# Token shift of the MLP by three on-chip transfers in place of transposes and shifted copies

## The chip, the core and the metric

One core of a Trainium2 chip runs the whole program. The metric is device time in microseconds (us): 1885.98 us before, the median of three runs (1883.88 to 1886.82). Engines are named as the profile names them: PE is TensorE's matmuls, PEld its weight loads, DVE is VectorE, ACT ScalarE, POOL GpSimd, SP the queue that issues the transfers.

## What is computed

Sixteen sequences of 512 tokens by 128 features pass through a normalised state-space block (SSD) and then a two-layer transformer with local attention; at the end of each layer stands the MLP. The part of the reference that the change touches, for one sequence `x` of a layer:

```python
t1, t2 = jnp.split(x, 2, axis=-1)                     # shift_token
t2 = jnp.pad(t2, ((0, 0), (1, 0), (0, 0)))[:, :-1]    # second half of the features: one token later
h = jnp.concatenate([t1, t2], axis=-1)
h = (h - h.mean(-1)) / jnp.sqrt(h.var(-1) + 1e-05) * lg + lb
a, g = jnp.split(h @ w1 + b1, 2, axis=-1)
x = x + (a * gelu(g)) @ w2 + b2
```

So features 0 to 63 of a token stay, and features 64 to 127 come from the token before; the first token gets zeros. All data is float32.

## The kernel before

The 16 sequences are worked on in pairs, slot z = 0 and z = 1. Every piece of work is a *step* (`turn_hn`, `ln_stats`, ...) with a slot and a layer, and each step belongs to one engine. A pass of the main loop runs the list `PASS` of all steps of a pair, with the pair's stages overlapped across passes. The table `ORDER` lists the steps of a pass in one sequence; every engine walks the same sequence and issues its own steps in that order, waiting on semaphores that count finished steps. So an engine that waits in one step issues nothing of what stands behind it. The loop runs 8 times; before it runs a short list `FIRST`, after it `LAST`, which is one MLP and its output with nothing beside it. There are 33 MLPs: 4 in each pass and the one of `LAST`. In the order in which a pass reaches them they are called here **A** (slot 1, layer 1, of the pair before), **B** (slot 0, layer 0), **C** (slot 1, layer 0) and **D** (slot 0, layer 1).

A tile of one sequence is [128, 4, 128]: token 128 m + p stands in partition p, block m. A shift by one token is a shift by one partition. Before, the MLP turned the tile twice for it: `x_turn` (PE, L559) transposes the residual stream `xres` into PSUM tile `pM`, features on partitions; `x_lo` (ACT, L774) copies features 0 to 63 to `hM` as they are, `x_hi` (DVE, L932) copies features 64 to 127 one column to the right; `turn_h` (PE, L566) transposes back into `pM`. Then `ln_stats` (DVE, L943 and L947) takes mean and variance from PSUM, `ln_rstd` (POOL, L1153 and L1154) the reciprocal root, `ln_apply` (DVE, L958) writes the normalised rows `hn`, and `turn_hn` (PE, L571) transposes those for the matrix products `up_g`, `up_a` and `down`.

The step that starts an MLP's chain is `wo_add` (DVE, L1075): it adds the last block of the attention's output to `xres`. Beside the chain run the attention of the other slot, the projections of the next (`proj`, `rope`, `qk_sum`, `turn_q`, `turn_k`) and the SSD steps (`turn_xn`, `ssd_proj`, `ct_evac`, `dt_abs`, `decay`, `ssd_g`, `ssd_seg`).

SP issues every transfer, in the same sequence: `v_shift` and `v_next` move halves of the attention's values from `v_odd` to `v_even` within the on-chip buffer, 64 partitions of 2 KB each; `load` and `store` move a whole tile from and to memory; all weights come in once at the start. `pv` (PE, L714) reads `v_even`.

Of the kernel before, what the change touches and what calls it, by code (L numbers as in the profile page):

```python
# [30 lines left out]
P = 128  # L31
D = 128
# [67 lines left out]
def mlp_steps(z, layer):  # L100

    s = [(n, z, layer, 0) for n in ("x_turn", "x_lo", "x_hi", "resid_bias", "turn_h")]
    s += ln_steps(z, layer, "h")
    s += [(n, z, layer, 0) for n in ("turn_hn", "ln_affine")]
    s += [(n, z, layer, j) for j in range(CHUNKS) for n in ("up_g", "gelu", "up_a", "gate")]
    return s + [("down", z, layer, 0), ("resid", z, layer, 0)]
# [32 lines left out]
def beside(one, other):  # L139
# [57 lines left out]
def build(nc, x, w_xproj, dt_bias, a_log, d_skip, wqkv, q_scale, k_scale, wo, ln_g, ln_b, w1, b1, w2, b2, const, out):  # L197
# [9 lines left out]
    with ctx:  # L207
# [45 lines left out]
        hM = sb("hM", [P, T])  # L253
# [60 lines left out]
        def semaphore(name):  # L314
            return ctx.enter_context(nc.semaphore(name))
# [45 lines left out]
        s_turn_h = semaphore("s_turn_h")  # L361
# [7 lines left out]
        s_x_turn = semaphore("s_x_turn")  # L369
        s_x_lo = semaphore("s_x_lo")  # L370
        s_x_hi = semaphore("s_x_hi")
        s_turn_xn = semaphore("s_turn_xn")
        s_v_evac = semaphore("s_v_evac")
        s_v_next = semaphore("s_v_next")
        s_v_shift = semaphore("s_v_shift")
# [63 lines left out]
        def _(sp):  # L439
# [30 lines left out]
            def section(count):  # L470
                for name, z, layer, arg, n in count.steps():
# [13 lines left out]
                    elif name == "load":  # L485
# [3 lines left out]
                        if count.first:  # L489
                            load(0, 2)  # L490
                        else:
                            load(z, (2 * count.section + (2 if z == 0 else 1)) % SEQS)
                    elif name == "store":
# [11 lines left out]
                if count.first:  # L505
# [4 lines left out]
                    sp.sem_inc(s_hold, 1)  # L510
                    sp.sem_inc(s_v_shift, 16 * count.rest("v_shift"))
# [21 lines left out]
        def _(pe):  # L533
            mm, turn = nc.tensor.matmul, nc.tensor.transpose

            def section(count):
                for name, z, layer, arg, n in count.steps():
# [16 lines left out]
                    elif name == "x_turn":  # L554

                        pe.wait_ge(s_wo_add, count.nth("wo_add", 4 * MLP_PHASE[z, layer]))
                        pe.wait_ge(s_resid, count.so_far("resid"))
                        for m in range(BLK):
                            last = turn(pM[:, 0, m * P:(m + 1) * P], xres[z][:, m, :], ident)  # L559
                        last.then_inc(s_x_turn, 1)  # L560
                    elif name == "turn_h":
                        pe.wait_ge(s_x_lo, count.so_far("x_lo"))
                        pe.wait_ge(s_x_hi, count.so_far("x_hi"))
                        pe.wait_ge(s_gate, count.so_far("gate"))
                        for m in range(BLK):
                            last = turn(pM[:, 1, m * P:(m + 1) * P], hM[:, m * P:(m + 1) * P], ident)  # L566
# [681 lines left out]
```

## Time and profile before

| | |
|---|---|
| median of three runs | 1885.98 us |
| profiled execution, its own time | 1882.83 us |
| its span, first to last instruction | 1880.9 us |
| PE busy | 1641.9 us, 87% of the span |
| DVE, ACT, POOL busy | 1307.9, 1254.7, 974.4 us |
| granted TensorE clock, mean | 0.97 |
| one pass of the loop | about 218 us, 8 of them |

The page of the profile is one execution. A busy time is the time in which an engine had an instruction of the program under way; the rest is waiting, and the profile names for each wait the engine that ended it. A timeline row joins instructions of one line that follow each other: its start, the time to the end of the last, and in square brackets the idle time before. The view by stretch sums each engine's busy time between two times, with the granted clock (1.00 is 2.4 GHz, 0.50 is 1.2 GHz), the mean busy share of the 16 DMA engines and what they moved.

### The profile page before, as it was taken

How to read it: one execution, taken by the hardware profiler on the slowest of the kernel's cores; microseconds unless marked ns; L12 is line 12 of the kernel's file. 1: busy time of each engine (PE TensorE's matmuls, PEld its weight loads, DVE VectorE, ACT ScalarE, POOL GpSimd, SP SyncE). 2: the span in 40 equal slices, each digit the busy share in tenths (PEclk: the TensorE clock that was granted, in tenths of full speed). 3: DMA queues.
4: the chain of work that ended last, by engine and by line, in shares of the span. 5: the costliest groups of instructions: out<-in, count | busy, mean ns of one | idle time of the engine just before them, and what ended most of it. 6: DMA issues, size and time to landing. Idle time of an engine off the chain costs nothing.

```text
span 1880.9 us, 48750 instructions
## 1 busy us (share of the span) xinstructions
PE 1641.9 (87%) x15711; PEld 1126.7 (60%) x15711; DVE 1307.9 (70%) x3310; ACT 1254.7 (67%) x3772; POOL 974.4 (52%) x1024
## 2 busy tenths in 40 slices
PE   3569988999979999899979999799998999799995
PEld 2347655666657666576556666576665766566663
DVE  3546777677767778567767777667775677677784
ACT  1258666877668677676668676686677766686763
POOL 1553566336644385435663466534854356544663
PEclk9779999999999999999999999999999999999998
DMA  3000111001110001101110001101101011100101
GB/s 106 23 16 10 27 26 34 16 13 29 26 31 16 24 22 26 28 10 27 30 31 19 18 21 26 31 16 26 27 18 31 10 29 24 31 21 20 22 23 27
DMA packets 43958, 47.62 MB, mean 25 GB/s; under 512 B 7746, under 2 KB 28268, under 8 KB 43692
## 3 DMA queue, kind: packets, MB, share of 16 engines
q1 hardware_dynamic: 43692, 44.20, 9.8%
q8 instruction: 151, 2.47, 0.6%
q14 instruction: 115, 0.94, 0.2%
HBM read 9.45 MB, written 4.46 MB: 7 GB/s over the span
## 4 chain that ended last, share of the span: by engine, by line
PE 48%; issue 17%; POOL 14%; DVE 13%; ACT 6%; POOLq 0%; DVEq 0%; SPq 0%; ACTq 0%; DMA 0%
PE pQ L604 8%; PE pO L714 5%; PE pO L727 4%; PE pQ L612 3%; PE pT L701 3%; POOL rot L1192 3%; PE pM L578 3%; PE pS L693 3%; PE pT L722 3%; PE pM L591 2%; POOL y L1171 2%; POOL rot L1201 2%; PE pM L585 2%; PE pQ L621 2%; DVE rs L1005 2%
## 5 line engine op out<-in xcount | busy, mean ns | idle before, releaser
L1192 POOL TENSOR_TENSOR rot<-rot,rs 128x512 f32<-128x512 f32 x264 | 334.9, 1271 | 315.7 <-DVE rs L1005 315.5
L1201 POOL TENSOR_TENSOR rot<-rot,rnorm 128x512 f32<-128x512 f32 x264 | 272.1, 1043 | 281.5 <-ACT rnorm L823 278.3
L865 ACT ACTIVATE probs<-pS,nmx 128x128 f32<-128x128 f32 x1024 | 361.4, 380 | 1.0 <-DVE nmx L1057 0.2
L604 PE MATMUL pQ<-wqkv_s,hT 128*128 128x512 f32 x528 | 279.3, 632 | 7.9 <-ACT qT L774 4.0
L1057 DVE TENSOR_REDUCE nmx<-pS 128x4 f32<-128x512 f32 x256 | 169.5, 683 | 101.4 <-PE pS L693 100.6
L1002 DVE TENSOR_TENSOR rot<-pQ,tab_c 128x512 f32<-128x512 f32 x264 | 180.7, 684 | 79.7 <-ACT sq L817 77.7
L865 ACT ACTIVATION_READ_ACCUMULATOR probs<-pS,nmx 128x1 f32 x1024 | 226.4, 221 | 0.0
L817 ACT ACTIVATE sq<-pQ 128x512 f32<-128x512 f32 x264 | 158.9, 602 | 98.4 <-PE pQ L604 97.2
L774 ACT ACTIVATE probsT<-pT 128x512 f32<-128x512 f32 x256 | 152.9, 597 | 84.1 <-PE pT L701 84.1
L1005 DVE TENSOR_TENSOR rs<-pQ,tab_s 128x256 f32<-128x256 f32 x528 | 196.7, 414 | 0.0
L714 PEld LDWEIGHTS pO<-v_even,probsT 128*64 128x64 f32 x2048 | 128.9, 138 | 68.6 <-issue 67.4
L701 PEld LDWEIGHTS pT<-cst,probs 128*128 128x128 f32 x1024 | 116.3, 141 | 87.2 <-issue 68.6
L714 PE MATMUL pO<-v_even,probsT 128*64 128x64 f32 x2048 | 145.0, 224 | 22.6 <-ACT probsT L774 14.5
L612 PE MATMUL pQ<-wqkv_s,hT 128*128 128x512 f32 x264 | 140.2, 613 | 25.7 <-DVE rs L1005 25.7
L701 PE MATMUL pT<-cst,probs 128*128 128x128 f32 x1024 | 159.5, 278 | 3.0 <-issue 2.2
L1011 DVE TENSOR_REDUCE ss<-sq 128x16 f32<-128x1024 f32 x132 | 159.7, 1210 | 1.7 <-issue 1.4
L693 PE MATMUL pS<-kT,qT 64*64 64x128 f32 x4096 | 142.2, 277 | 8.4 <-issue 8.4
L714 PE MATMUL pO<-v_odd,probsT 128*64 128x64 f32 x2048 | 146.6, 225 | 0.0
L727 PEld LDWEIGHTS pO<-wo_s,oT 128*128 128x128 f32 x1024 | 125.5, 191 | 32.0 <-ACT oT L774 23.9
L727 PE MATMUL pO<-wo_s,oT 128*128 128x128 f32 x1024 | 138.9, 279 | 5.9 <-ACT oT L774 5.9
L693 PEld LDWEIGHTS pS<-kT,qT 64*64 64x64 f32 x4096 | 125.8, 137 | 20.0 <-issue 11.7
L604 PEld LDWEIGHTS pQ<-wqkv_s,hT 128*128 128x128 f32 x528 | 89.5, 196 | 72.0 <-issue 67.4
(133 smaller groups left out, 3291.4 us busy)
## 6 DMA issues: line engine op xcount, KB each, us to landing
v_even<-v_odd SPq DMA_DIRECT2D x231, 128.0 KB, 2.2
xin<-in_L_attn_x_dram SPq DMA_DIRECT2D x19, 256.0 KB, 3.0
out_dram<-outb SPq DMA_DIRECT2D x17, 256.0 KB, 2.4
wqkv_s<-in_L_ffn_wqkv_dram SPq DMA_DIRECT2D x2, 768.0 KB
cst<-const_dram SPq DMA_DIRECT2D x1, 960.0 KB, 4.6
w_s<-in_L_ffn_w_dram SPq DMA_DIRECT2D x2, 341.0 KB
wo_s<-in_L_ffn_wo_dram SPq DMA_DIRECT2D x2, 256.0 KB
w_s<-in_L_ffn_w_dram SPq DMA_DIRECT2D x4, 64.0 KB
```

The lines of the kernel that those rows point to most:

```text
L604: mm(pQ[:, a, :], hT[:, m * P:(m + 1) * P], wqkv_s[:, layer, a * INNER:(a + 1) * INNER], start=True, stop=True).then_inc(s_proj, 1)
L612: mm(pQ[:, a, :], hT[:, m * P:(m + 1) * P], wqkv_s[:, layer, 2 * INNER:3 * INNER], start=True, stop=True).then_inc(s_proj_v, 1)
L693: last = mm(pS[a:a + WIN, g, h * P:(h + 1) * P], qT[z][r:r + DH, h, lo:lo + WIN], keys, start=False, stop=h == 3, skip_group_check=True)
L701: last = turn(pT[:, h * P:(h + 1) * P], probs[:, (n - 1) % 2, h, :], ident)
L714: last = mm(pO[row:row + WIN, (2 * c + g) * DH:(2 * c + g + 1) * DH], probsT[:, g, c, row:row + WIN], values[:, m, 2 * c + g, :], start=Tr ...
L727: last = mm(pO[:, 0:D], oT[:, c, :], wo_s[:, layer, c, :], start=c == 0, stop=c == 3)
L865: last = activation(probs[:, (n - 1) % 2, h, :], pS[:, (n - 1) % 2, h * P:(h + 1) * P], ACT.Exp, bias=nmx[:, (n - 1) % 2, h:h + 1], accum_ ...
L1002: v.tensor_tensor(c, x, tab_c[:, layer, m, a, :].unsqueeze(1).to_broadcast([P, HEADS, DH]), ALU.mult)
L1005: last = v.tensor_tensor(o[:, :, lo:lo + hf], x[:, :, other:other + hf], table, ALU.mult)
L1057: v.tensor_reduce(nmx[:, (n - 1) % 2, :], pS[:, (n - 1) % 2, :].rearrange("p (h j) -> p h j", h=4), AX.X, ALU.max, negate=True).then_inc(s ...
L1192: g.tensor_tensor(rot[:, slot, a, :], rot[:, slot, a, :], rs[:, slot, a, :], ALU.add).then_inc(s_rope_add, 1)
L1201: g.tensor_tensor(x, x, scale, ALU.mult).then_inc(s_qk_scale, 1)
```

## The change

The steps `x_turn`, `x_lo`, `x_hi` and `turn_h` go, with the tile `hM`. In their place comes one SP step, `h_shift`: three transfers from `xres` to a new tile `hs` that holds the shifted rows, tokens on partitions. The first moves features 64 to 127 of partitions 0 to 126 one partition on, the second features 0 to 63 as they are, the third the last partition's rows into partition 0 of the next block. `ln_stats` and `ln_apply` read `hs` in place of PSUM. The table `ORDER` is a new one for all engines (`PASS` has 12 steps fewer).

```diff
 def mlp_steps(z, layer):
-    s = [(n, z, layer, 0) for n in ("x_turn", "x_lo", "x_hi", "resid_bias", "turn_h")]
+    s = [(n, z, layer, 0) for n in ("h_shift", "resid_bias")]
     s += ln_steps(z, layer, "h")
...
 ORDER = [
-    0, 289, 394, 395, 1, 396, 286, 3, 2, 397, 288, 398, 401, 287, 4, 399, 402, 5, 290, 291, 405, 6, 406, 407,
+    286, 0, 1, 382, 383, 2, 384, 385, 386, 3, 5, 4, 288, 387, 389, 390, 395, 11, 6, 393, 289, 12, 290, 397, 7,
...
-        hM = sb("hM", [P, T])
+        hs = sb("hs", [P, BLK, D])
...
+                    elif name == "h_shift":
+
+                        sp.wait_ge(s_h_shift, 48 * count.nth("h_shift", n - 1))
+                        sp.sem_inc(s_hold, 1)
+                        sp.wait_ge(s_wo_add, count.nth("wo_add", 4 * MLP_PHASE[z, layer]))
+                        sp.sem_inc(s_hold, 1)
+                        sp.wait_ge(s_ln_apply, count.so_far("ln_apply"))
+                        half = D // 2
+                        sp.dma_start(hs[1:P, :, half:D], xres[z][0:P - 1, :, half:D]).then_inc(s_h_shift, 16)
+                        sp.dma_start(hs[:, :, 0:half], xres[z][:, :, 0:half]).then_inc(s_h_shift, 16)
+                        sp.dma_start(hs[0:1, 1:BLK, half:D], xres[z][P - 1:P, 0:BLK - 1, half:D]).then_inc(s_h_shift, 16)
...
-                    elif name == "x_turn":
-
-                        pe.wait_ge(s_wo_add, count.nth("wo_add", 4 * MLP_PHASE[z, layer]))
-                        pe.wait_ge(s_resid, count.so_far("resid"))
-                        for m in range(BLK):
-                            last = turn(pM[:, 0, m * P:(m + 1) * P], xres[z][:, m, :], ident)
-                        last.then_inc(s_x_turn, 1)
-                    elif name == "turn_h":
-                        pe.wait_ge(s_x_lo, count.so_far("x_lo"))
-                        pe.wait_ge(s_x_hi, count.so_far("x_hi"))
-                        pe.wait_ge(s_gate, count.so_far("gate"))
-                        for m in range(BLK):
-                            last = turn(pM[:, 1, m * P:(m + 1) * P], hM[:, m * P:(m + 1) * P], ident)
-                        last.then_inc(s_turn_h, 1)
                     elif name == "turn_hn":
                         pe.wait_ge(s_ln_apply, count.so_far("ln_apply"))
+                        pe.wait_ge(s_resid, count.so_far("resid"))
...
-                    elif name == "x_lo":
-                        act.wait_ge(s_x_turn, count.so_far("x_turn"))
-                        copy(hM[0:D // 2, :], pM[0:D // 2, 0, :]).then_inc(s_x_lo, 1)
...
-                    elif name == "x_hi":
-                        dve.wait_ge(s_x_turn, count.so_far("x_turn"))
-                        v.tensor_copy(hM[D // 2:D, 1:T],
-                                      pM[D // 2:D, 0, 0:T - 1]).then_inc(s_x_hi, 1)
...
                         if kind == "h":
-                            dve.wait_ge(s_turn_h, count.so_far("turn_h"))
+                            dve.wait_ge(s_h_shift, 48 * count.so_far("h_shift"))
                         if kind == "o":
                             dve.wait_ge(s_resid, count.so_far("resid"))
-                        src = {"h": pM[:, 1, :].rearrange("p (m d) -> p m d", m=BLK), "o": xres[z]}[kind]
+                        src = {"h": hs, "o": xres[z]}[kind]
...
-            v.memset(hM[D // 2:D, 0:1], 0.0)
+            v.memset(hs[0:1, 0, D // 2:D], 0.0)
```

SP's list at C, changed kernel, in its order (the names carry the slot; in brackets what a row waits for):

```order
L491 ISA
L493 REGISTER_ALU [waits s_h_shift]
L495 REGISTER_ALU [waits s_wo_add]
L497 DMA hs<-xres1 127x4x64 [waits s_ln_apply]
L498 DMA hs<-xres1 128x4x64
L499 DMA hs<-xres1 1x3x64
L471 REGISTER_ALU
L473 REGISTER_ALU [waits s_v_shift]
L474 DMA v_even0<-v_odd0 64x512 [waits s_v_evac]
```

The three transfers are new in this list; a value transfer stands right behind them. The first has 127 partitions of four runs of 64 numbers (256 bytes).

DVE's list at C, before: `qk_sum` (ss, ssc), `ct_evac` (CT) and `dt_abs` (zb, nz) stand ahead of the statistics:

```order
L1011 TENSOR_REDUCE ss<-sq 128x16
L919 REGISTER_ALU
L1012 TENSOR_REDUCE ssc<-ss 128x16
L1014 ISA
L1015 COPY CT<-pS 64x512
L1018 TENSOR_SCALAR zb<-tok,ssd_par 128x4
L919 REGISTER_ALU
L1019 SCALAR_TENSOR_TENSOR nz<-zb 128x4
L943 BN_STATS stats<-pM 128x6 x4
L919 REGISTER_ALU
L947 BN_AGGR mv<-stats 128x2 x4
```

and now, in the changed kernel:

```order
L928 BN_STATS stats<-hs 128x6 x4
L908 REGISTER_ALU
L932 BN_AGGR mv<-stats 128x2 x4
L1002 ISA
L1003 TENSOR_SCALAR zb<-tok,ssd_par 128x4
L908 REGISTER_ALU
L1004 SCALAR_TENSOR_TENSOR nz<-zb 128x4
L1000 COPY CT<-pS 64x512
L996 TENSOR_REDUCE ss<-sq 128x16
L908 REGISTER_ALU
L997 TENSOR_REDUCE ssc<-ss 128x16
```

The statistics moved ahead of those three steps, which now stand between them and `ln_apply`.

PE's list at C, before, from `turn_h` to `turn_hn`:

```order
L566 MATMUL pM<-cst,hM 128x128 x4
L612 MATMUL pQ<-wqkv_s,hT 128x512
L649 MATMUL pS<-CT,BT 128x128 x4
L621 MATMUL pQ<-cst,rot 128x128 x4
L630 MATMUL pQ<-cst,rot 128x128 x4
L604 MATMUL pQ<-wqkv_s,hT 128x512 x2
L654 MATMUL pT<-masks_h,ident_h 128x512
L655 MATMUL pT<-R,cst 128x512
L656 MATMUL pO<-adt,cst 128x4
L657 MATMUL pO<-adt,ones 128x4
L569 REGISTER_ALU
L571 MATMUL pM<-cst,hn 128x128 x4
```

and now, from the last `wo` (L722) to `turn_hn` (L566):

```order
L722 MATMUL pO<-wo_s,oT 128x128 x4
L631 MATMUL pO<-cst,xn 128x128 x4
L634 REGISTER_ALU
L635 MATMUL pS<-xnT,wx_bc 128x512
L637 MATMUL pS<-wx_tok,xnT 128x65 x4
L607 MATMUL pQ<-wqkv_s,hT 128x512
L616 MATMUL pQ<-cst,rot 128x128 x4
L644 MATMUL pS<-CT,BT 128x128 x4
L625 MATMUL pQ<-cst,rot 128x128 x4
L599 MATMUL pQ<-wqkv_s,hT 128x512
L563 REGISTER_ALU
L566 MATMUL pM<-cst,hn 128x128 x4
```

Two transposes are gone, and one `proj` and the four matrix products of `ssd_seg` (pT, pO) moved behind `turn_hn`.

## Rows read from the trace of the kernel before

**Rows 1.** The page, part 1: busy us, share, instructions

```profile
PE 1641.9 (87%) x15711; PEld 1126.7 (60%) x15711; DVE 1307.9 (70%) x3310; ACT 1254.7 (67%) x3772; POOL 974.4 (52%) x1024
```

**Rows 2.** Groups by line: busy us, mean ns | idle before

```profile
L559 PE MATMUL pM<-cst,xres 128*128 128x128 f32 x132 | 24.4, 315 | 3.4 <-DVE xres L1075 3.4
...
L566 PE MATMUL pM<-cst,hM 128*128 128x128 f32 x132 | 20.5, 278 | 4.5 <-ACT hM L774 3.2 <-issue 1.3
...
L958 DVE TENSOR_SCALAR hn<-pM,mv,rstd 128x128 f32<-128x128 f32 x132 | 45.0, 403 | 12.2 <-POOL rstd L1154 12.2
...
L958 DVE TENSOR_SCALAR outb<-xres,mv,rstd 128x128 f32<-128x128 f32 x68 | 32.3, 534 | 1.6 <-POOL rstd L1154 1.6
```

**Rows 3.** Timeline (start us, us, engine, line), MLP behind the loop

```profile
1851.92 0.29 DVE L1075 TENSOR_TENSOR xres<-xres,pO 128x128 f32<-128x128 f32 x1 [2.59 <-PE pO L727]
...
1854.49 0.89 DVE L943 BATCH_NORM_STATS2 stats<-pM 128x6 f32<-128x128 f32 x4 [0.83 <-PE pM L566]
...
1858.92 1.12 PE L571 MATMUL pM<-cst,hn 128*128 128x128 f32 x4 [4.54 <-DVE hn L958]
```

**Rows 4.** Timeline, DVE and PE, second pass, MLP B

```profile
381.17 0.29 DVE L1075 TENSOR_TENSOR xres<-xnew,pO 128x128 f32<-128x128 f32 x1 [0.15 <-PE pO L727]
...
382.01 0.60 PE L621 MATMUL pQ<-cst,rot 128*128 128x128 f32 x4
...
389.82 0.60 PE L571 MATMUL pM<-cst,hn 128*128 128x128 f32 x4
```

**Rows 5.** Timeline, DVE and PE, second pass, MLP C

```profile
415.41 0.29 DVE L1075 TENSOR_TENSOR xres<-xnew,pO 128x128 f32<-128x128 f32 x1 [0.49 <-PE pO L727]
...
417.71 1.22 DVE L1011 TENSOR_REDUCE ss<-sq 128x16 f32<-128x1024 f32 x1
...
421.26 0.38 DVE L947 BATCH_NORM_AGGREGATE mv<-stats 128x2 f32<-128x6 f32 x4 [0.15 <-DVE stats L943]
...
422.98 1.95 PE L604 MATMUL pQ<-wqkv_s,hT 128*128 128x512 f32 x4 [0.45 <-ACT qT L774]
424.77 0.38 PE L654 MATMUL pT<-masks_h,ident_h 128*128 128x512 bf16 x1
...
426.21 0.63 PE L571 MATMUL pM<-cst,hn 128*128 128x128 f32 x4
```

**Rows 6.** Timeline, DVE and PE, second pass, MLP D

```profile
481.14 0.29 DVE L1075 TENSOR_TENSOR xres<-xres,pO 128x128 f32<-128x128 f32 x1
...
490.18 0.60 PE L571 MATMUL pM<-cst,hn 128*128 128x128 f32 x4
```

**Rows 7.** Timeline, DVE and PE, start of the third pass, MLP A

```profile
543.04 0.29 DVE L1075 TENSOR_TENSOR xres<-xres,pO 128x128 f32<-128x128 f32 x1 [2.59 <-PE pO L727]
...
555.50 0.69 DVE L1002 TENSOR_TENSOR rot<-pQ,tab_c 128x512 f32<-128x512 f32 x1 [1.85 <-ACT sq L817]
...
561.45 0.66 PE L571 MATMUL pM<-cst,hn 128*128 128x128 f32 x4 [0.71 <-DVE hn L958]
```

**Rows 8.** The page, and the DMA issues: xcount, KB, us to landing

```profile
DMA packets 43958, 47.62 MB, mean 25 GB/s; under 512 B 7746, under 2 KB 28268, under 8 KB 43692
...
v_even<-v_odd SPq DMA_DIRECT2D x231, 128.0 KB, 2.2
...
w_s<-in_L_ffn_w_dram SPq DMA_DIRECT2D x2, 42.5 KB
...
b_s<-in_L_ffn_b_dram SPq DMA_DIRECT2D x4, 0.3 KB
```

**Rows 9.** Sums by stretch while transfers run (last: PEclk, DMA, GB/s)

```profile
4.68:5.67 0.99, 0.00 (x0) 0.00 (x0) 0.64 (x6) 0.00 (x0) 0.00 (x0) 1.00 0.82 194
282.90:283.95 1.05, 1.05 (x3) 0.49 (x4) 1.02 (x5) 0.00 (x0) 0.00 (x0) 1.00 0.59 125
487.50:488.60 1.10, 1.10 (x9) 0.93 (x10) 0.69 (x3) 1.10 (x3) 1.10 (x2) 1.00 0.96 274
```

**Rows 10.** Sums by stretch, TensorE after its wait at the loop start

```profile
547.10:551.00 3.90, 3.38 (x40) 2.52 (x41) 0.69 (x1) 0.00 (x0) 0.00 (x0) 0.50 0.01 4
```

More of the change, by code:

```diff
@@ L360, in build @@
         s_tok_evac = semaphore("s_tok_evac")
-        s_turn_h = semaphore("s_turn_h")
         s_turn_hn = semaphore("s_turn_hn")
@@ L368, in build @@
         s_up_g = semaphore("s_up_g")
-        s_x_turn = semaphore("s_x_turn")
-        s_x_lo = semaphore("s_x_lo")
-        s_x_hi = semaphore("s_x_hi")
         s_turn_xn = semaphore("s_turn_xn")
@@ L374, in build @@
         s_v_next = semaphore("s_v_next")
+        s_h_shift = semaphore("s_h_shift")
         s_v_shift = semaphore("s_v_shift")
@@ L510, in section @@
                     sp.sem_inc(s_hold, 1)
+                    sp.sem_inc(s_h_shift, 48 * count.rest("h_shift"))
                     sp.sem_inc(s_v_shift, 16 * count.rest("v_shift"))
@@ L732, in section @@
                     pe.sem_inc(s_turn_x, count.rest("turn_x"))
-                    pe.sem_inc(s_turn_h, count.rest("turn_h"))
                     pe.sem_inc(s_turn_hn, count.rest("turn_hn"))
@@ L736, in section @@
                     pe.sem_inc(s_up_a, count.rest("up_a"))
-                    pe.sem_inc(s_x_turn, count.rest("x_turn"))
                     pe.sem_inc(s_down, count.rest("down"))
@@ L881, in section @@
                     act.sem_inc(s_shift_lo, count.rest("shift_lo"))
-                    act.sem_inc(s_x_lo, count.rest("x_lo"))
                     act.sem_inc(s_ln_affine, count.rest("ln_affine"))
@@ L954, in section @@
                             dve.wait_ge(s_stored[z], count.section * 16)
-                        src = {"h": pM[:, 1, :].rearrange("p (m d) -> p m d", m=BLK), "o": xres[z]}[kind]
+                        src = {"h": hs, "o": xres[z]}[kind]
                         dst = {"h": hn, "o": outb[z]}[kind]
@@ L1080, in section @@
                     dve.sem_inc(s_shift_hi, count.rest("shift_hi"))
-                    dve.sem_inc(s_x_hi, count.rest("x_hi"))
                     dve.sem_inc(s_ln_stats, count.rest("ln_stats"))
```

65 rows, old and new, of the table ORDER are left out of this document.

## The prediction

> **What bounds the kernel now.** I read the page first: TensorE is busy 87% of the span [rows 1], so it waits 1880.9 - 1641.9 = 239 us in all, and work taken from it should show. Then the groups by line: the change takes the transposes `x_turn` and `turn_h` away, 24.4 + 20.5 = 44.9 us of TensorE, with 3.4 + 4.5 us of waits just before them [rows 2]. If TensorE alone set the end, 52.8 us would be the most that can be won. Last the timeline, at the five places where an MLP begins, since there the change puts a transfer into a chain: from the end of `wo_add` to `turn_hn`. Where nothing runs beside it (behind the loop) that chain has 1852.21 to 1854.49, 2.28 us, up to the statistics, and 4.43 us from there to `turn_hn` [rows 3]. In the loop it takes 8.36 us at B, 10.51 at C, 8.75 at D and 18.12 at A, where the loop's turn lies in it [rows 4 to 7]; TensorE is full of other work meanwhile, and waits 0.71 us at A for `turn_hn` and not at all at B, C and D. So the old chain just fits under the work beside it. A longer one will be seen.
>
> **How long the transfers take.** No row shows 256-byte runs from buffer to buffer, so I bound them. A value transfer lands 2.2 us after issue [rows 8], and in one of them the rows move in a stretch of 1.05 us [rows 9]: 1.15 us are start and end.
>
> How many of the 16 DMA engines share one transfer? The page counts 7,746 packets under 512 bytes [rows 8]. 512 are runs of the four scale loads (256 bytes each), 2,388 are single numbers of the small loads, 4 bytes a partition (wx_tok, ssd_par, lng_s, lnb_s and b_s: 16 loads of 128 partitions and 4 of 85). 4,846 are left. The 21 issue rows add to 307 transfers; with one closing 4-byte packet from each of 16 engines that would be 4,912, and 66 are missing. Six transfers have 85 partitions (the 42.5 KB and 0.3 KB rows of [rows 8]): 66 = 6 x 11, so each of these closed on 5 engines, not 16. 5 is the largest number up to 16 that divides 85; those of 64 and 128 partitions closed on 16. By the same sharing, 127, a prime, gives 1: the first transfer, 127 x 4 = 508 runs, would go through one DMA engine alone. The Trainium skill, page "DMA: Bandwidth & Descriptors", section "Why a DMA increments its semaphore by 16 and not by 1", states this outright: the number of engines is the largest up to 16 that divides the slowest dimension of both sides, and it names 127 partitions as a case of 1. The trace agrees, 5 for 85; no run here shows 127 yet.
>
> What does one run cost on one engine? While four 256-byte loads drain, the 16 engines move 194 GB/s, 12.1 each: 21 ns for 256 bytes. In a value transfer a busy engine moves 125 / (16 x 0.59) = 13.2 GB/s: 19 ns. With 512-byte runs it is 274 / (16 x 0.96) = 17.8 GB/s, which is 14.4 ns for 256 bytes, or 28.7 ns if a run of 256 costs what one of 512 does [rows 9]. I take 21, the row with 256-byte runs, and keep 14.4 and 28.7 as ends; a 2 KB run costs 155 ns, so cost follows bytes and the far end (155 for each) is no candidate. The same engine also carries its 32 runs of the second transfer and one of the third: 541 x 21 ns = 11.4 us, and L = 1.15 + 11.4 = 12.5 us from `wo_add` to the statistics, in place of 2.28 (ends 8.9 and 16.7).
>
> **Part by part.** `x_lo`, `x_hi`: off ACT and DVE, which are busy 67% and 70% and had them between other waits; counted at nothing by themselves, since the stretches below are taken whole. The removed transposes lie inside the same stretches, so no separate credit is given: where the chain is late, TensorE waits in their place.
>
> DVE stops at `ln_stats` until the transfers land; behind it in its list stand, at C, `dt_abs`, `ct_evac`, `qk_sum` and only then `ln_apply`, and TensorE's `ssd_g` and `ssd_seg` wait for these.
> B: L + 4.43 = 16.9 us to `turn_hn`, where before it took 8.36, of which 0.43 (one `turn_q`, from 382.01 to the next) is now done ahead: +9.0 [rows 4].
> C: behind the landing come statistics, `qk_sum`, `ct_evac` and `dt_abs`, 417.71 to 421.64 = 3.93 us before, then `ln_apply` and a gap, 1.42: L + 5.35 = 17.85. One `proj` (half of 422.98 to 424.77, 0.9) and `ssd_seg` (1.44) are still to come: 17.85 + 2.34 - 10.51 = +9.7 [rows 5].
> D: as C, `decay` in place of `qk_sum` (an estimate, 5.4); here `ssd_seg` was behind `turn_hn` and is now ahead of it: 17.9 - 8.75 - 1.44 = +7.7 [rows 6].
> A: the transfers start in the loop's turn. Behind the landing DVE has the same work that took 555.50 to 561.45, 5.95 us: L + 5.95 = 18.45 against 18.12, +0.3 [rows 7].
> Per pass 26.7 us, eight passes 214. The MLP behind the loop adds 12.5 - 2.28 = 10.2.
>
> Three more terms. After its 4 us wait at the loop start TensorE runs 3.9 us at a granted clock of 0.50, the lower of its two levels [rows 10]: up to 2 us lost per stop, and I count all 2 for the three new ones, +48 (ends 0 and 48). A stop lets ACT, DVE and POOL catch up, so later waits shrink; TensorE has 239 us of them, 30 per pass: I take 1 us per stop, -24 (ends 0 and -48). `ln_apply` reads the buffer: from PSUM a part took 403 ns, from the buffer (`outb`) 534 on the mean [rows 2], 0.52 us more per MLP, 17 in all; I take 6, as POOL has little to do while the chain is late. The Trainium skill, "SBUF — State Buffer", section "SBUF: two separate sides", speaks against this edit: VectorE and GpSimd lock each other out of a shared pair of ports for a whole instruction; the 534 against 403 agrees.
>
> SP: behind the wait for `wo_add` stand value transfers, and on the one DMA engine their shares queue behind 508 runs. I cost that at nothing: at each of the four places the `pv` that reads the next value transfer stands in TensorE's list behind the `turn_hn` that already waits for the same landing. Without that cover it would be the 2.2 us of a landing each. The issue of three transfers costs SP time only.
>
> Sum: 214 + 10 + 48 - 24 + 6 = 254 us. On the profiled execution, 1882.83 us (span 1880.9 and 1.9 around it), 2137; that run is 3.15 below the median, so 2140.
>
> **Rivals.**
> All 16 engines share the first transfer, whatever its partitions. Then L is about 0.9 (three issues) + 2.2 to 3.0, say 3.4; B -0.1, C +0.6, D -1.4, A -0.5 at most: -11 over eight passes, +1 behind the loop, +6 for `ln_apply`, 1882: not slower. For it speaks that the count of closing packets is an inference; against it that it comes out even. B, C and D together turn from loss to gain below L = 3.7 us (3L = 3.50 + 2.82 + 4.79), A aside. By more overlap than this, at most the 52.8 us could come.
> Runs cost as 512-byte ones do: L = 16.7, 4.2 us more at four places in eight passes and once behind, +138: 2278. For it: short runs cost more per byte; against it the 21 ns row.
> Runs cost 14.4 ns: L = 8.9, 3.6 less at B, C, D and behind the loop, A bottoms out: -90, 2050. For it: a single engine meets no crowd of 15 others; against it, the busy engines of the value transfer at 19.
>
> **How the numbers follow.** My forecast 0.53 (own range 2090 to 2190), dear runs 0.2, cheap runs 0.2, all engines 0.07. The time is 2140; the range 2030 to 2300 holds the first three with some give for the clock and the catching up, and leaves out the fourth. About 0.2% (4 us) is what a measurement can tell. Only the rival with all engines can be no slower: faster 0.04, same 0.02, slower 0.94.
>
> **What would show it.** Right: the transfer rows of `hs` land 10 to 17 us after issue; DVE's largest new wait is `ln_stats` for that landing; POOL and TensorE idle with it at B, C and D, some 8 to 10 us each, and hardly at A; a lower granted clock behind each stop; TensorE's busy share near 75%. Wrong: a landing of 3 to 4 us and TensorE still at 87%. If the landing is as said and the time is far off, the failing step is the stretch sums: what the stop gives back later, or what it delays.

## The result: 11% slower, and the profile after

| | before | after |
|---|---|---|
| median of four runs each | 1885.21 us | 2091.27 us (2090.05 to 2095.1) |
| ratio | | 1.1096, 95% interval 1.1077 to 1.1115 |
| span of the profiled execution | 1880.9 us | 2093.3 us |
| granted TensorE clock, mean | 0.970 | 0.911 |

The forecast was 2140 us in a range of 2030 to 2300.

From the page of the changed kernel: busy time, packets, and the chain that ended last.

```profile
PE 1677.9 (80%) x15447; PEld 1141.6 (55%) x15447; DVE 1291.0 (62%) x3277; ACT 1245.6 (60%) x3739; POOL 976.6 (47%) x1024
DMA packets 78371, 56.21 MB, mean 27 GB/s; under 512 B 42165, under 2 KB 62687, under 8 KB 78111
PE 59%; SPq 12%; DVE 10%; issue 7%; DMA 4%; POOL 4%; ACT 3%; DVEq 0%; POOLq 0%; ACTq 0%
PE pQ L599 10%; SPq L498 10%; PE pO L709 5%; PE pM L573 4%; PE pT L696 4%; PE pO L722 4%; PE pM L586 4%; PE pS L688 4%; DMA hs<-xres 4%; PE pM L580 3%; PE pQ L607 3%; PE pT L717 2%; PE pQ L625 2%; PE pQ L616 2%; PE pS L644 2%
```

TensorE has 264 instructions fewer and is busy 36 us longer [rows 1]. Against the 1641.9 - 44.9 = 1597.0 us that the same instructions took before [rows 1, 2] that is 81 us, at a lower clock. Its idle time rose from 239 to 415 us. So the 212 us of span are -44.9 of transposes, +81 of slower TensorE and +176 of waits.

The packets tell how many DMA engines took part, as in the prediction. Those under 512 bytes grew from 7,746 [rows 8] by 34,419 = 33 x 1043: 508 + 512 + 3 runs of 256 bytes and 20 closing packets, 16 for the 128-partition transfer, 3 for the short one, **1 for the first**. (The page gives only the sum of 20; that the short one has 3 follows from run 2 below.)

The place B in the second pass, as in [rows 4]: the last `wo_add`, SP's three issues, and the chain behind them. A row is start, duration, instruction and, in brackets, the idle time before.

```profile
414.43 0.28 DVE L1060 TENSOR_TENSOR xres<-xnew,pO 128x128 f32<-128x128 f32 x1
414.88 0.76 SPq L497 DMA_DIRECT2D hs<-xres  x1
415.69 6.41 SPq L498 DMA_DIRECT2D hs<-xres  x1
422.15 0.78 SPq L499 DMA_DIRECT2D hs<-xres  x1
...
424.77 0.87 DVE L928 BATCH_NORM_STATS2 stats<-hs 128x6 f32<-128x128 f32 x4 [7.40 <-DMA hs<-xres]
...
427.76 2.05 DVE L943 TENSOR_SCALAR hn<-hs,mv,rstd 128x128 f32<-128x128 f32 x4 [1.01 <-POOL rstd L1138]
...
429.87 1.11 PE L566 MATMUL pM<-cst,hn 128*128 128x128 f32 x4 [8.22 <-DVE hn L943]
```

`wo_add` ends at 414.71, the statistics begin 10.06 us later (L of the prediction), and TensorE has run dry for 8.22 us when `hn` comes. In the packets of this stretch the 256-byte runs last from 1.57 to 9.46 us behind `wo_add`.

The waits of the same trace: who waited for whom, us in total, times, the longest.

```profile
DVE stats L928 <- DMA hs<-xres: 218.2, 33, 12.3
...
PE pS L644 <- DVE CT L1000: 110.8, 17, 7.3
...
PE pM L566 <- DVE hn L943: 93.4, 17, 16.8
```

The last two are where TensorE pays: at B, and behind the loop, it waits at `turn_hn`; at C and D one step earlier, at `ssd_g` (L644), whose `ct_evac` stands behind `ln_stats` in DVE's list. There 110.8 / 17 is 6.5 us each time.

Then the clock. Stretches of the changed kernel around that stop at B (columns: us, five engines' busy times, granted clock, DMA share, GB/s):

```profile
414.70:429.87 15.17, 5.96 (x97) 5.04 (x97) 5.45 (x18) 6.33 (x23) 4.91 (x7) 0.86 0.20 44
429.87:431.90 2.03, 2.03 (x22) 1.70 (x24) 0.74 (x2) 0.88 (x2) 1.81 (x3) 0.50 0.00 0
431.90:434.00 2.10, 2.10 (x22) 1.47 (x19) 0.90 (x2) 2.08 (x10) 1.72 (x3) 0.50 0.01 4
434.00:438.00 4.00, 4.00 (x45) 2.26 (x44) 0.79 (x2) 2.26 (x3) 0.00 (x0) 0.78 0.00 0
```

and of the kernel before at the same place:

```profile
389.82:392.00 2.18, 2.18 (x40) 1.71 (x39) 0.48 (x3) 2.18 (x8) 0.69 (x1) 1.00 0.00 0
392.00:396.00 4.00, 4.00 (x47) 2.28 (x46) 2.38 (x10) 3.27 (x8) 1.64 (x3) 1.00 0.00 0
```

Behind the stop TensorE is fully busy for 4.1 us at 1.2 GHz, the lower level; before, it ran there at 2.4.

### The profile page after: what moved, and what is told of

It is laid out like the page before. It is cut to its first block, busy times and chain, and to the rows that moved or that the text cites. A ratio compares the mean times of both kernels' runs of the same rounds, so it can differ in the third digit from the quotient of the medians.

```text
span 2093.3 us, 48333 instructions
## 1 busy us (share of the span) xinstructions
PE 1677.9 (80%) x15447; PEld 1141.6 (55%) x15447; DVE 1291.0 (62%) x3277; ACT 1245.6 (60%) x3739; POOL 976.6 (47%) x1024
## 4 chain that ended last, share of the span: by engine, by line
PE 59%; SPq 12%; DVE 10%; issue 7%; DMA 4%; POOL 4%; ACT 3%; DVEq 0%; POOLq 0%; ACTq 0%
PE pQ L599 10%; SPq L498 10%; PE pO L709 5%; PE pM L573 4%; PE pT L696 4%; PE pO L722 4%; PE pM L586 4%; PE pS L688 4%; DMA hs<-xres 4%; PE pM L580 3%; PE pQ L607 3%; PE pT L717 2%; PE pQ L625 2%; PE pQ L616 2%; PE pS L644 2%
## 5 line engine op out<-in xcount | busy, mean ns | idle before, releaser
L1185 POOL TENSOR_TENSOR rot<-rot,rnorm 128x512 f32<-128x512 f32 x264 | 272.1, 1043 | 260.8 <-ACT rnorm L813 259.5
L599 PE MATMUL pQ<-wqkv_s,hT 128*128 128x512 f32 x528 | 297.8, 664 | 15.8 <-ACT hT L767 9.8
L1137 POOL TENSOR_SCALAR veps<-mv 128x4 f32<-128x4 f32 x50 | 11.7, 234 | 358.2 <-DVE mv L932 358.2
L709 PEld LDWEIGHTS pO<-v_even,probsT 128*64 128x64 f32 x2048 | 135.9, 144 | 64.5 <-issue 62.0
L928 DVE BATCH_NORM_STATS2 stats<-hs 128x6 f32<-128x128 f32 x132 | 28.8, 281 | 218.2 <-DMA hs<-xres 218.2
L709 PE MATMUL pO<-v_even,probsT 128*64 128x64 f32 x2048 | 152.9, 231 | 12.7 <-DVE xres L1060 7.6
L709 PE MATMUL pO<-v_odd,probsT 128*64 128x64 f32 x2048 | 154.0, 232 | 0.0
L607 PE MATMUL pQ<-wqkv_s,hT 128*128 128x512 f32 x264 | 142.3, 621 | 12.7 <-DVE rs L990 11.8
L722 PE MATMUL pO<-wo_s,oT 128*128 128x128 f32 x1024 | 137.4, 277 | 0.0
L688 PEld LDWEIGHTS pS<-kT,qT 64*64 64x64 f32 x4096 | 127.3, 138 | 18.5 <-issue 9.9
```

The costliest lines, as they stand in the source:

```text
L599: mm(pQ[:, a, :], hT[:, m * P:(m + 1) * P], wqkv_s[:, layer, a * INNER:(a + 1) * INNER], start=True, stop=True).then_inc(s_proj, 1)
L607: mm(pQ[:, a, :], hT[:, m * P:(m + 1) * P], wqkv_s[:, layer, 2 * INNER:3 * INNER], start=True, stop=True).then_inc(s_proj_v, 1)
L688: last = mm(pS[a:a + WIN, g, h * P:(h + 1) * P], qT[z][r:r + DH, h, lo:lo + WIN], keys, start=False, stop=h == 3, skip_group_check=True)
L709: last = mm(pO[row:row + WIN, (2 * c + g) * DH:(2 * c + g + 1) * DH], probsT[:, g, c, row:row + WIN], values[:, m, 2 * c + g, :], start=Tr ...
L722: last = mm(pO[:, 0:D], oT[:, c, :], wo_s[:, layer, c, :], start=c == 0, stop=c == 3)
L1185: g.tensor_tensor(x, x, scale, ALU.mult).then_inc(s_qk_scale, 1)
```

## The experiments

Two factors were changed together: how `hs` is filled, and the order. The first five runs part them.

**1. Split: 112 and 15 partitions** in place of 127.

```diff
-sp.dma_start(hs[1:P, :, half:D], xres[z][0:P - 1, :, half:D])
+sp.dma_start(hs[1:113, :, half:D], xres[z][0:112, :, half:D])
+sp.dma_start(hs[113:P, :, half:D], xres[z][112:P - 1, :, half:D])
```

> Only the first of the three transfers is changed: its 127 partitions go as 112 and then 15, same bytes, same 508 runs of 256 B, one more issue on SP. Theory 1 (the loss is that 127 partitions go through one DMA engine): the 112 go through 16 engines and the 15 through 15, so no engine has more than some 28 + 4 + 32 = 64 runs, at 14.6 ns about 1 us instead of 7.9; wo_add to ln_stats falls from 10.1 us to about 4, made of 1.15 us before the first issue moves, four issues of 0.78 us and 1 us of runs; SP's 6.4 us in the second transfer's issue (L498) shrinks to 0.8; 6 us less in each of 33 MLPs is about 200 us: 1890 us, between 1860 and 1910. Theory 2 (the new order is the loss): stays near 2090, since the order is that of the changed kernel. Theory 3 (256-B runs between on-chip buffers are slow on whatever engines): stays above 2050.

(The count that `ln_stats` waits for goes from 48 to 64 with it, here and in run 3.) Measured: 1920.92 us (ratio to before 1.0196, 1.0161 to 1.0231). Splitting one transfer takes back 170 of the 206 us, so the second and the third theory fall. The place B of this trace:

```profile
390.38 0.28 DVE L1061 TENSOR_TENSOR xres<-xnew,pO 128x128 f32<-128x128 f32 x1
393.28 0.77 SPq L500 DMA_DIRECT2D hs<-xres  x1
395.04 0.87 DVE L929 BATCH_NORM_STATS2 stats<-hs 128x6 f32<-128x128 f32 x4 [1.72 <-DMA hs<-xres]
400.15 0.66 PE L567 MATMUL pM<-cst,hn 128*128 128x128 f32 x4 [2.54 <-DVE hn L944]
```

L is 4.38 us. The packets, from its page:

```profile
DMA packets 79362, 56.22 MB, mean 29 GB/s; under 512 B 43156, under 2 KB 63678, under 8 KB 79102
```

43,156 - 7,746 is 33 x 1073 and one more: 1023 runs and 50 closing packets, 16 + 15 + 16 + 3. The time is 11 us above the expected range: the 6 us were counted for all 33 MLPs, but at A the time to `turn_hn` hardly changes (20.9 us for 21.3, table below).

**2. No shift: 128 partitions to the same 128** (the third transfer goes to a spare tile).

```diff
-sp.dma_start(hs[1:P, :, half:D], xres[z][0:P - 1, :, half:D])
+sp.dma_start(hs[:, :, half:D], xres[z][:, :, half:D])
```

> The first transfer takes all 128 partitions to the same partitions, so the token shift is left out (the third transfer's row goes to a spare tile): four runs more than before in the first transfer, nothing else. Theory 1 (127 has no divisor up to 16, 128 has 16): 20 to 30 packets close each transfer differently (16 rather than 1 for the first, so 33 x 15 = 495 more), wo_add to ln_stats falls to about 3.5 us, the time to 1850 to 1900. Theory 2 (order) and theory 3 (256-B runs as such): near 2090. A fourth: the cost is the move to another partition and not the count; then this run is fast but the split of 112 and 15, which still shifts, stays slow.

This kernel leaves the token shift out, so it computes something else; only its time is of use. Measured: 1891.54 us (1.0034, 1.0022 to 1.0047). The place B and the packets:

```profile
386.99 0.28 DVE L1061 TENSOR_TENSOR xres<-xnew,pO 128x128 f32<-128x128 f32 x1
390.54 0.87 DVE L929 BATCH_NORM_STATS2 stats<-hs 128x6 f32<-128x128 f32 x4 [0.61 <-DMA hx<-xres]
DMA packets 78998, 56.25 MB, mean 30 GB/s; under 512 B 42792, under 2 KB 63314, under 8 KB 78738
```

L is 3.27 us at B and 3.3 at D. With one more partition in the transfer the program takes 200 us less. The fourth theory falls with run 1, which shifts and is fast. The packets, 42,792 - 7,746 = 33 x 1062, are 1027 runs and 35 closing packets: 16 + 16 and, for the short transfer, 3.

**3. 122 and 5 partitions.**

```diff
+sp.dma_start(hs[1:123, :, half:D], xres[z][0:122, :, half:D])
+sp.dma_start(hs[123:P, :, half:D], xres[z][122:P - 1, :, half:D])
```

> The first transfer as 122 and then 5 partitions. Theory 1 with the engine count as the largest divisor up to 16: 122 = 2 x 61 goes through 2 engines, 5 through 5. The busiest engine has 244 runs + 4 + 32 = 280, at 14.6 ns 4.1 us: wo_add to ln_stats about 5.5 to 6 us, the time between the split at 112 and the changed kernel, 1930 to 1980 us. Were the engines filled evenly for any even count, this run would be as fast as the split at 112 (about 1890). Theories 2 and 3: near 2090.

Measured: 1998.23 us (1.0599, 1.0577 to 1.0621); L 6.5 us at C and D; at B 8.0 to 8.3 in five passes and 6.5 in three. The packets (42,364 under 512 bytes) give 33 x 1049 and one more: 26 closing, 2 + 5 + 16 + 3. So 122 went through two engines: between one and sixteen in engines, in L and in time. The time is 18 us over the range. L was longer than the 5.5 to 6 us expected, everywhere by 0.5 us or more and in five passes at B by 2; why B differs was not followed up, and the 18 us were not parted. The place C:

```profile
441.53 0.29 DVE L1061 TENSOR_TENSOR xres<-xnew,pO 128x128 f32<-128x128 f32 x1 [1.25 <-PE pO L723]
442.81 2.84 SPq L498 DMA_DIRECT2D hs<-xres  x1
448.31 0.87 DVE L929 BATCH_NORM_STATS2 stats<-hs 128x6 f32<-128x128 f32 x4 [3.98 <-DMA hs<-xres]
```

**4. The order of before with the changed kernel's transfers**: `ORDER` alone is exchanged, `h_shift` standing where `x_turn` stood. Its first row:

```diff
-    286, 0, 1, 382, 383, 2, 384, 385, 386, 3, 5, 4, 288, 387, 389, 390, 395, 11, 6, 393, 289, 12, 290, 397, 7,
+    0, 287, 382, 383, 1, 384, 286, 3, 2, 385, 386, 389, 4, 387, 390, 5, 288, 393, 6, 394, 395, 11, 401, 289, 388,
...
```

> The transfers of the changed kernel, unchanged, in the order of the kernel before: h_shift stands where x_turn stood, and x_lo, x_hi and turn_h are dropped. Theory 1: the lone engine still takes 7.9 us of every MLP, wo_add to ln_stats stays about 10 us at the places where SP is free, the time 2060 to 2150. Theory 2 (the new order is the loss, the transfers are not): near the kernel before, 1870 to 1910.

Measured: 2118.78 us (1.124, 1.1219 to 1.126). The new order is not the loss; with the same transfers it is 27 us faster than the old. One difference between the two orders stands in their groups by line, the changed kernel first and this run second (busy us, mean ns):

```profile
L943 DVE TENSOR_SCALAR hn<-hs,mv,rstd 128x128 f32<-128x128 f32 x132 | 58.6, 505 | 9.6 <-POOL rstd L1138 9.6
L939 DVE TENSOR_SCALAR hn<-hs,mv,rstd 128x128 f32<-128x128 f32 x132 | 88.0, 725 | 16.8 <-POOL rstd L1134 16.8
```

This is `ln_apply`: the same 132 instructions take 29 us more of VectorE in the old order. Why is said below, under `ln_apply`; how much of the 27 us it makes was not parted.

**5. The order of before with the split**: the edits of runs 1 and 4 together.

> The order of the kernel before and the first transfer split into 112 and 15 partitions, the fourth corner of order times engine count. If the two costs add: the split took 170 us from the new order (2091 to 1921) and the old order cost 27 us more with the lone engine (2119), so 2119 - 170 = 1949 us. If the new order is only better at hiding a long wait, the old order with a short one comes nearer to the split in the new order: 1915 to 1930. Below 1915 the new order would be a loss of its own.

Measured: 1967.04 us (1.0441, 1.0421 to 1.0461), further from the new order (46 us) than with the lone engine. None of the three numbers held: a short wait makes the order matter more, not less.

**6. The 127-partition transfer issued last.** The chain of the changed kernel puts 10% of the span on SP's L498: SP is held in the second issue.

```profile
L497 SPq DMA_DIRECT2D hs<-xres x33: 755/779/835, 116.0 to 2056.5; - x33
L498 SPq DMA_DIRECT2D hs<-xres x33: 6409/6490/6539, 116.9 to 2057.4; - x33
L499 SPq DMA_DIRECT2D hs<-xres x33: 756/773/798, 123.4 to 2064.0; - x33
```

(Shortest, median and longest issue in ns of the changed kernel.) Is that the cost, or its shadow?

```diff
-sp.dma_start(hs[1:P, :, half:D], xres[z][0:P - 1, :, half:D])
 sp.dma_start(hs[:, :, 0:half], xres[z][:, :, 0:half])
 sp.dma_start(hs[0:1, 1:BLK, half:D], xres[z][P - 1:P, 0:BLK - 1, half:D])
+sp.dma_start(hs[1:P, :, half:D], xres[z][0:P - 1, :, half:D])
```

> The changed kernel with its 127-partition transfer issued last of the three instead of first. Theory (the lone engine is the cost, and SP's 6.4 us in L498 only its shadow): SP's issues fall to 0.8 us each, the lone engine starts about 1.5 us later, wo_add to ln_stats about 11.7 us, the time about 2130 us, between 2100 and 2140. Rival (the chain of waits puts 10% of the span on SP's L498, so SP held is the cost): the time falls by up to 6 us in 33 places, to 1900 to 2000.

Measured: 2126.88 us (1.1283, 1.1262 to 1.1303). With the slow transfer last, at B:

```profile
421.17 0.77 SPq L498 DMA_DIRECT2D hs<-xres  x1
421.99 0.76 SPq L499 DMA_DIRECT2D hs<-xres  x1
422.95 9.17 SPq L480 DMA_DIRECT2D v_even<-v_odd  x2
431.26 0.87 DVE L928 BATCH_NORM_STATS2 stats<-hs 128x6 f32<-128x128 f32 x4 [8.29 <-DMA hs<-xres]
```

The hold moves to whatever is issued next, the value transfers (the first of the two in the row of 9.17 us takes 6.26), and the time follows the landing: L 10.95 instead of 10.06 us, 36 us slower. The line that the chain names is a shadow of the lone engine.

**7. Issue early.** Blocks 0 to 2 go as soon as three `wo_add` are done, block 3 behind the fourth, and `ln_stats` takes the blocks in two steps.

```diff
+sp.wait_ge(s_ln_apply, count.so_far("ln_apply"))
+sp.wait_ge(s_wo_add, count.nth("wo_add", 4 * MLP_PHASE[z, layer] - 1))
+sp.dma_start(hs[1:113, 0:3, half:D], xres[z][0:112, 0:3, half:D])
...
+sp.wait_ge(s_wo_add, count.nth("wo_add", 4 * MLP_PHASE[z, layer]))
+sp.dma_start(hs[1:113, 3, half:D], xres[z][0:112, 3, half:D])
...
```

> The split transfers are issued in two steps: blocks 0 to 2 and row 127 of each block as soon as the third of the four wo_add has ended (5.9 to 7.0 us before the fourth in the split's trace), block 3 behind the fourth; ln_stats takes blocks 0 to 2 without waiting for block 3. Three issues instead of four stand behind the last wo_add and one BATCH_NORM_STATS2 (281 ns) instead of four behind the landing. Theory (what counts is the time from the last wo_add to the end of ln_stats, at some 29 us of kernel for one us of it, from 2091 - 1921 over 10.1 - 4.4): 1.0 + 0.65 us less than in the split, so wo_add to the first turn_hn at the place B 7.8 us and the time about 1875, between 1855 and 1895. Rival: more issues and three waits on SP cost what the early start gives: 1910 or more.

Measured: 1919.15 us (1.0188, 1.0168 to 1.0208), no gain. At C and D it did what it should (8.3 and 9.4 us to `turn_hn`, from 11.3 and 10.9); at B it came to 12.5 from 9.5:

```profile
389.92 0.28 DVE L1071 TENSOR_TENSOR xres<-xnew,pO 128x128 f32<-128x128 f32 x1
390.09 0.67 SPq L498 DMA_DIRECT2D hs<-xres  x1
398.33 0.29 DVE L939 BATCH_NORM_STATS2 stats<-hs 128x6 f32<-128x128 f32 x1 [3.31 <-DMA hs<-xres]
```

The "early" issue starts at 390.09, 0.11 us before the last `wo_add` ends: seven issues then stand where four did. What held it shows in run 8.

**8. Early, and the unshifted half written by VectorE** in `wo_add`, so that only two issues are left behind it.

```diff
+link(v.tensor_tensor(hs[:, m, 0:D // 2], before[:, m, 0:D // 2], pO[:, 0:D // 2], ALU.add))
 v.tensor_tensor(xres[z][:, m, :], before[:, m, :], pO[:, 0:D], ALU.add).then_inc(s_wo_add, 1)
```

> As the two steps above, and the half that isn't shifted is written by VectorE in wo_add (one more 128x64 addition in each of 128 wo_add, chained to the one after it) instead of by a transfer: two issues behind the last wo_add. Theory of the wait alone: another 0.7 us less, about 1855 us. Rival: 128 additions and their chaining, some 0.3 to 0.5 us each, sit on the path that ends the attention; 40 to 60 us of VectorE, of which some 30 at the four last wo_add of a pass would be seen: 1880 to 1900.

Measured: 1898.89 us (1.007, 1.005 to 1.0089). The number is the rival's, the reason is not: B has the late issue again, ahead of the last `wo_add`'s end by only 0.36 us:

```profile
387.49 0.67 SPq L498 DMA_DIRECT2D hs<-xres  x1
387.57 0.29 DVE L1073 TENSOR_TENSOR xres<-xnew,pO 128x128 f32<-128x128 f32 x1
```

SP's wait there is for all `ln_apply` listed so far, the output norm's among them, which reads `xres` and not `hs` and comes just ahead of the last `wo_add`.

**9. The same, waiting only for the `ln_apply` that reads `hs`** (and the chaining left out in layer 0).

```diff
-sp.wait_ge(s_ln_apply, count.so_far("ln_apply"))
+sp.wait_ge(s_ln_apply, count.nth("ln_apply", {(1, 1): 0, (0, 0): 1, (1, 0): 3, (0, 1): 4}[z, layer]))
```

> The two steps with the half written by VectorE, and one thing mended: at the place B the first step waited for the ln_apply of the output norm, which reads xres and not hs, and so was issued 0.36 us before the last wo_add instead of 5.9 to 7; now it waits for the last ln_apply that reads hs. The chained addition stays only where wo_add works in place (layer 1). Theory: the transfers are then hidden at B, C and D as they already are at C and D (ln_stats 2.62 to 3.5 us behind wo_add, without a stop); at B ln_stats ends at 3.5 instead of 5.28 us, 1.8 us in each of 8 passes and as much as 0.5 us of TensorE's slower clock: 1899 - 16 = 1883 us, between 1873 and 1890. Rival: the early transfers at B meet others on the queue and the time stays at 1899.

Measured: 1870.18 us, ratio 0.9918 (0.9903 to 0.9933): **0.8% faster than the kernel before**, clear of noise. B of this trace:

```profile
377.49 0.67 SPq L498 DMA_DIRECT2D hs<-xres  x1
...
384.32 0.28 DVE L1075 TENSOR_TENSOR xres<-xnew,pO 128x128 f32<-128x128 f32 x1
384.63 0.62 SPq L503 DMA_DIRECT2D hs<-xres  x1
385.29 0.84 SPq L504 DMA_DIRECT2D hs<-xres  x1
...
387.05 0.86 DVE L937 BATCH_NORM_STATS2 stats<-hs 128x6 f32<-128x128 f32 x4
...
392.13 0.33 PE L572 MATMUL pM<-cst,hn 128*128 128x128 f32 x1 [0.73 <-DVE hn L952]
```

The four statistics run without a stop: the landing ends no wait at B and D, and at C one of 0.36 to 0.75 us in four passes of eight; and `turn_hn` follows `wo_add` by 7.53 us where before it took 8.36. It gained 13 us more than expected; TensorE's busy time fell to 1615.3 us, 13.5 below run 8. The wait and the chaining changed together, so what each brought is not parted.

**10. The same transfers in the order of before**: the edits of runs 9 and 4 together.

> The same transfers in the order of the kernel before. If with a hidden shift the order no longer matters, 1875 to 1890. If the new order is better at whatever is left (it was by 27 us with the lone engine and by 46 with the split), 1910 to 1930: SP reaches h_shift at B 2 us late in this order and ln_stats at A starts 13 us behind wo_add. If the old order fits the short wait of the kernel before, it is below 1875 and beats both.

Measured: 1942.83 us (1.03, 1.0284 to 1.0316). With these transfers the order is worth 73 us, more than was expected. In the order of before, then, even the best transfers tried (1943 us) lose to the transposes (1885). The fourth corner, the transposes in the new order, was not run; so run 9 does not show that the transfers as such beat the transposes.

All runs in one view: time from the last `wo_add` to `turn_hn` (median over the passes), the mean pass from the second on, and the median time. "New" and "old" are the orders.

| run | B | C | D | A | behind the loop | pass | time |
|---|---|---|---|---|---|---|---|
| before (old) | 8.4 | 10.5 | 8.8 | 18.6 | 6.7 | 218.1 | 1885 |
| changed kernel: 127 (new) | 15.2 | 17.6 | 18.3 | 21.3 | 16.4 | 242.8 | 2091 |
| 6: 127 last (new) | 16.0 | 18.3 | 19.7 | 22.1 | 17.7 | 246.5 | 2127 |
| 3: 122 + 5 (new) | 13.1 | 14.0 | 14.1 | 20.8 | 14.2 | 230.9 | 1998 |
| 1: 112 + 15 (new) | 9.5 | 11.3 | 10.9 | 20.9 | 11.2 | 221.9 | 1921 |
| 2: 128, no shift (new) | 8.4 | 10.6 | 9.8 | 20.1 | 10.2 | 217.8 | 1892 |
| 7: early, held at B (new) | 12.5 | 8.3 | 9.4 | 20.7 | 12.5 | 221.4 | 1919 |
| 8: 7 with half by VectorE (new) | 9.5 | 8.3 | 9.4 | 19.9 | 11.3 | 219.5 | 1899 |
| 9: 8 with the shorter wait (new) | 7.5 | 8.1 | 9.4 | 20.1 | 11.3 | 215.5 | 1870 |
| 4: 127 (old) | 17.8 | 17.1 | 16.4 | 18.5 | 14.6 | 245.9 | 2119 |
| 5: 112 + 15 (old) | 12.1 | 11.4 | 10.3 | 18.7 | 9.5 | 227.6 | 1967 |
| 10: 9 (old) | 9.3 | 11.5 | 9.7 | 18.2 | 8.3 | 223.8 | 1943 |

## Why the prediction came out, point by point

**One engine for 127 partitions: right, and it is the loss.** The packet count gives 1 closing packet for 127, 2 for 122, 16 for 112 and 15 for 15, and the time follows them in runs 1 to 3. These are the numbers by the rule in the Trainium skill, page "DMA: Bandwidth & Descriptors", section "Why a DMA increments its semaphore by 16 and not by 1"; every transfer here agrees.

**The price of a run on that engine: too dear.** The step "I take 21, the row with 256-byte runs" failed: 541 runs take 7.9 us, 14.6 ns each. That is the price of the rival "a single engine meets no crowd of 15 others"; it gave 2050 us since its L of 8.9 lacked what follows. The other part of L was too small, 2.2 us (10.1 - 7.9) and not 1.15: 1.4 us pass between the first issue's start and the first packet, and 0.6 between the last packet and `ln_stats`. L came to 10.1 instead of 12.5. At B, C, D in eight passes this is 24 x 2.4 = 58 us: more than the 49 by which the forecast was high.

**B, C, D.** With the right L the forecast's own steps give 10.1 + 4.43 = 14.5 us at B (measured 15.2) and 15.45 + 2.34 = 17.8 at C (17.6). For D they give 15.5, and it took 18.3: there `hn` is ready at 547.04, and TensorE, late with the list ahead of it (`ssd_g`, `turn_x`, `turn_k`, `ssd_seg`) since its wait of 6.49 us, reaches `turn_hn` 2.1 us later:

```profile
543.31 2.05 PE L644 MATMUL pS<-CT,BT 64*128 64x128 f32 x8 [6.49 <-DVE CT L1000]
...
545.93 1.11 DVE L943 TENSOR_SCALAR hn<-hs,mv,rstd 128x128 f32<-128x128 f32 x4
...
549.15 0.63 PE L566 MATMUL pM<-cst,hn 128*128 128x128 f32 x4
```

**A: the wrong cause.** "Behind the landing DVE has the same work" gave +0.3 us; it took 2.7 more, about 22 us in eight passes. The transfer is the smaller part of it: all runs in the new order stand at 19.9 to 22.1 whether L is short or long, all in the old at 18.2 to 18.7. In the split's trace, `wo_add` at 553.14, the landing ended nothing here:

```profile
564.01 0.86 DVE L929 BATCH_NORM_STATS2 stats<-hs 128x6 f32<-128x128 f32 x4
...
571.56 2.91 DVE L944 TENSOR_SCALAR hn<-hs,mv,rstd 128x128 f32<-128x128 f32 x4
571.61 1.04 POOL L1186 TENSOR_TENSOR rot<-rot,rnorm 128x512 f32<-128x512 f32 x1 [2.24 <-ACT rnorm L814]
572.61 1.27 POOL L1170 TENSOR_TENSOR xb<-xres,b_s 128x512 f32<-128x512 f32 x1
...
574.60 0.65 PE L567 MATMUL pM<-cst,hn 128*128 128x128 f32 x4 [1.41 <-DVE hn L944]
```

What every run in the new order has is a longer `ln_apply` at A: its four parts take 2.91 us, where from PSUM they took 1.36. Its start moved less: 17.2 us behind `wo_add` before, 18.3 in the changed kernel, 17.1 in runs 2 and 9. So 1.55 of the 2.7 us are `ln_apply` itself, a term that the forecast had elsewhere and smaller, and 1.1 lie ahead of it, which a shorter landing takes away (runs 2 and 9).

**Behind the loop**: +9.7 us for +10.2, by luck. SP issues a load and a store there first and starts the transfers 2.2 us behind `wo_add`, so L was 12.3 us, close to the 12.5 of the forecast, with a transfer that is 2.4 us shorter.

**Clock and catching up: both mis-sized, against each other.** The forecast had 251 us of waits in its sum (254 + 44.9 - 48, catching up and `ln_apply` included) and 48 of clock; measured are 176 and 81. The 2 us per stop are right at B (4.1 us at 0.50), but 0.78 follows for 4 us more; and some of the 81 has no large stop behind it: run 2, with 1.4 us at B, still needs 1635.6 us, 39 over the 1597.0. "TensorE's busy share near 75%" was 80%. That the sum came within 49 us is in part luck: 75 us too many of waits and 33 too few of clock.

**SP's queue: right, more narrowly than thought.** That "the issue of three transfers costs SP time only" held, but it is 8 us of it per MLP (414.88 to 422.93). The value transfers at B go out 8.4 us behind `wo_add` (3.6 in the split), and TensorE waited for them 1.5 us in the whole program, so the cover named, the `turn_hn` that waits longer, was there.

**`ln_apply` from the buffer**: 505 ns on the mean against 403 [rows 2], 13.6 us of VectorE; the forecast took 6 of a possible 17 on the path, "as POOL has little to do while the chain is late". That reason failed at A and B. In the changed kernel's trace the 76 parts with GpSimd idle took 340 ns on the mean, the 40 with GpSimd busy all the while 886 and up to 1305. The long ones, two at A and one at B, last about as long as one GpSimd instruction beside them (1.04 or 1.26 us); not every GpSimd instruction does this, for at C the parts beside one of 1.27 us take about 340 ns. From PSUM, before, GpSimd made no difference: 402 ns with it idle, 403 with it busy. In the old order more parts meet it: in run 4 it was busy under 63 of the 132, which took 1146 ns on the mean, against 334 for the 68 with it idle. At A and B `turn_hn` follows the end of `ln_apply` within 0.13 us, so 1.55 and 0.69 us stand in the chain there, 18 us in eight passes; at C and D `ln_apply` became 0.25 us shorter. That GpSimd is the cause is read from the traces; no run changed its work alone.

**The rival with all engines**: had it held, 1882 us at an L of 3.4. Run 2 has an L of 3.3 and 1892 us, so the price of that case came within 10 us, in part by luck: D took +1.0 us for -1.4, A +1.5 for -0.5, behind the loop +3.5 for +1. Its premise, that the partition count does not matter, was wrong.

## What to carry to other kernels

Count the engines of a transfer before its bytes: a first dimension without a divisor near 16 (127, 122) was worth splitting here even at the price of another issue on a chain that is seen. Hiding a landing brought more than shortening it: sent when three of four blocks were ready, and waiting only for the reader of its own buffer, the transfer ended no wait at B and D and a short one at C (1870 us, against 1921 with the split alone; run 9 also writes half of the rows on VectorE, and the two were not parted). A step that moves from PSUM to the buffer can become dependent on what GpSimd does beside it, and so on the order: look at the spread of its durations, not only at the mean. And where order and data path change together, try both crosswise: here the new order was a suspect and proved worth 27 to 73 us with the transfers.

## Not expected of the hardware

SP is held in the issue behind a lone-engine transfer, whichever that is: 6.4 to 6.5 us in 33 of 33, against 0.78 for the two others, 2.8 with two engines (L498, run 3) and 0.96 behind 112 partitions. Shown by run 6, where a value transfer behind it is held 6.21 to 6.26 us in 24 of 33; what inside the queue fills was not looked at. A lone engine moves 256-byte runs between on-chip buffers at 14.6 ns each, against 21 ns for an engine among 16 busy with loads from memory [rows 9]; whether the source or the company makes the difference was not parted.
